# The products with the values one slot later in the latents' cross attention

## The edit

On TensorE the products with the values of slot m - 1 stand in slot m, where those of slot m stood. The last slot's turns kt = 0 and 1 move behind the sixth values (those of slot 5). The values of slot 7 and the output product of the second batch stand behind the loop. The first batch's output product moves from slot 4 to slot 5. ScalarE's copy of bank 4 moves by one slot in the same way.

```diff
-                       4: ([], [("o", 0, 0)], [])}
+                       5: ([], [("o", 0, 0)], [])}
...
                     for kt in range(3) if m < SLOTS - 1 else (2,):
                         c_turn_p(m, kt)
-                    if m == SLOTS - 2:
-                        c_turn_p(m + 1, 0)
-                        c_turn_p(m + 1, 1)
                     for w in second:
...
-                    if m == SLOTS - 1:
-                        pe.wait_ge(c_o, SLOTS - 2)
-                        pe.wait_ge(c_yd, 1)
-                        c_out(1, (0, 1))
-                    c_values(m)
-                    if m == SLOTS - 1:
-                        c_out(1, (2,))
+                    if m > 0:
+                        c_values(m - 1)
+                    if m == SLOTS - 2:
+                        c_turn_p(m + 1, 0)
+                        c_turn_p(m + 1, 1)
                     for w in third:
...
+                pe.wait_ge(c_o, SLOTS - 2)
+                pe.wait_ge(c_yd, 1)
+                c_out(1, (0, 1))
+                c_values(SLOTS - 1)
+                pe.wait_ge(c_o, SLOTS - 1)
+                c_out(1, (2,))
                 pe.wait_ge(S_OF[L1.name].rows, 1)
...
-                    c_o_in(m)
+                    if m > 0:
+                        c_o_in(m - 1)
                     for w in third:
                         c_work(w)
...
+                c_o_in(SLOTS - 1)
```

## What the kernel has to compute

```python
q = l2norm(q) * q_scale
k = l2norm(k) * k_scale
sim = jnp.einsum('bhid,bhjd->bhij', q, k) * SCALE
sim = jnp.where(full_mask, sim, max_neg)
attn = jax.nn.softmax(sim.astype(jnp.float32), axis=-1)
out = jnp.einsum('bhij,bhjd->bhid', attn, v)
out = out.transpose(0, 2, 1, 3).reshape(b, m, INNER)
return layer_norm(out @ Wo, ln_o_w, ln_o_b)
```

## The kernel as it stood

| | |
|---|---|
| median of 3 runs | 209.06 us (209.0 to 209.37) |
| the profiled execution, its own time | 209.44 us |
| its span (slowest core, core 4) | 207.5 us |
| busy in the span: PE / PEld | 178.2 us (86%) / 129.8 us (63%) |
| busy in the span: DVE / ACT / POOL | 132.1 us / 130.0 us / 127.7 us |
| chain of waits by engine | PE 46%, ACT 16%, DVE 14%, POOL 12%, issue 6% |
| products with the values (L954) in the chain | 3% |

### Profiler output for the unedited kernel

How to read it: one execution, slowest core, us unless ns; L and a number is a source line. 1 busy time by engine, 2 the same in 40 slices (tenths; PEclk the granted TensorE clock), 3 DMA queues, 4 the chain that set the end, 5 groups by cost and what they waited for, 6 DMA issues and landing times.

```text
span 207.5 us, 3090 instructions; the slowest of 8 cores (206.4 to 207.5 us)
## 1 busy us (share of the span) xinstructions
PE 178.2 (86%) x955; PEld 129.8 (63%) x955; DVE 132.1 (64%) x347; ACT 130.0 (63%) x291; POOL 127.7 (62%) x144
## 2 busy tenths in 40 slices
PE   1379798889999796999979889799869999999983
PEld 1256676568887465654665465557747788888861
DVE  3459538676566958377873667575588556666562
ACT  3069638999766568698995878841366454454451
POOL 0569974699589746069864499952024955656640
PEclk9995899999999997899999999999999999999999
DMA  5999999500000000000000000000000000000001
GB/s 117 278 272 327 321 322 331 229 0 0 5 0 0 0 3 2 0 2 0 0 3 0 0 0 3 0 2 3 0 0 0 2 3 0 0 0 0 3 0 52
DMA packets 4994, 11.82 MB, mean 57 GB/s; under 512 B 497, under 2 KB 2290, under 8 KB 4850
## 3 DMA queue, kind: packets, MB, share of 16 engines
q1 hardware_dynamic: 4258, 10.07, 15.2%
q0 software_dynamic: 144, 1.18, 1.7%
q10 hardware_dynamic: 576, 0.38, 1.1%
HBM read 11.36 MB, written 0.26 MB: 56 GB/s over the span
## 4 chain that ended last, share of the span: by engine, by line
PE 46%; ACT 16%; DVE 14%; POOL 12%; issue 6%; DMA 2%; POOLq 1%; ACTq 0%; DVEq 0%
PE bank L761 16%; PE bank L773 10%; ACT sc L1234 6%; POOL w_lo L507 4%; DVE sc L1655 4%; POOL h_lo L530 4%; PE bank L954 3%; PE bank L632 3%; DMA first<-in_first 2%; PE bank L745 2%; PE bank L870 2%; ACT sq L1196 2%; PE bank L837 2%; DVE small L1659 2%; PE bank L893 2%
## 5 line engine op out<-in xcount | busy, mean ns | idle before, releaser
L530 POOL TENSOR_TENSOR h_lo<-h,h_hi 128x512 fp32r<-128x512 f32 x38 | 48.7, 1294 | 32.1 <-ACT h_hi L1131 32.0
L507 POOL TENSOR_TENSOR w_lo<-w_raw,w_hi 128x384 fp32r<-128x384 f32 (+1 forms) x40 | 40.5, 1035 | 10.1 <-DVE g L1509 2.9
L1121 ACT ACTIVATE act_t<-bank 128x512 f32<-128x512 f32 (+2 forms) x42 | 23.9, 578 | 25.3 <-PE bank L761 25.3
L1523 DVE TENSOR_TENSOR h<-act_t,bank 128x512 f32<-128x512 f32 x36 | 24.6, 686 | 22.6 <-ACT act_t L1121 22.4
L538 POOL TENSOR_TENSOR sc<-sc,small 128x320 f32<-128x320 f32 x32 | 22.5, 724 | 16.0 <-DVE small L1666 15.6
L1131 ACT CAST h_hi<-h 128x512 fp32r<-128x512 f32 (+2 forms) x42 | 24.7, 595 | 4.3 <-DVE h L1520 2.0
L761 PE MATMUL bank<-xs_hi,w_hi 128*128 128x512 f32 (+1 forms) x68 | 26.9, 396 | 0.0
L761 PE MATMUL bank<-xs_lo,w_hi 128*128 128x512 f32 (+1 forms) x68 | 26.7, 393 | 0.0
L761 PE MATMUL bank<-xs_hi,w_lo 128*128 128x512 f32 (+1 forms) x68 | 26.7, 393 | 0.0
L1534 DVE TENSOR_TENSOR h<-h,bank 128x512 f32<-128x512 f32 x36 | 24.2, 685 | 2.9
L1234 ACT ACTIVATE sc<-sc,small,rqb 128x320 f32<-128x320 f32 x32 | 20.7, 648 | 6.2 <-DVE small L1659 6.1
(11 more groups left out here) (220 smaller groups left out, 345.4 us busy)
## 6 DMA issues: line engine op xcount, KB each, us to landing
w_raw<-in_w SPq DMA_DIRECT2D x7, 576.0 KB, 19.1
w_raw<-in_w SPq DMA_DIRECT2D x8, 384.0 KB, 8.0
sel<-in_sel POOLq DMA_DIRECT2D x1, 1152.0 KB, 12.3
wa_raw<-in_wa SPq DMA_DIRECT2D x2, 384.0 KB, 10.4
w_raw<-in_w SPq DMA_DIRECT2D x1, 573.0 KB, 23.6
x_res<-in_x SPq DMA_DIRECT2D x2, 128.0 KB, 5.3
wA<-in_wA SPq DMA_DIRECT2D x1, 256.0 KB, 3.0
wo<-in_wo SPq DMA_DIRECT2D x1, 256.0 KB, 10.1
```

Source lines behind the costliest of these rows:

```text
L507: return pool.tensor_tensor(lo[:, at:at + width], raw[:, at:at + width], hi[:, at:at + width].bitcast(F32), ALU.subtract)
L530: pool.tensor_tensor(h_lo[0:w, u % HS_BUFS, :], h32[0:w, u % H_BUFS, :], h_hi[0:w, u % HS_BUFS, :].bitcast(F32), ALU.subtract).then_inc(S. ...
L1121: act.activation(act_t[0:w, u % 2, part], a_bank(u)[0:w, part], ACT.Silu).then_inc(S.silu, 1)
L1523: ins_ = dve.tensor_tensor(h, a, b, ALU.mult)
```

## A guess before measuring

No single engine was taken as full; waits alternate between VectorE's masking and ScalarE's exponentials, TensorE mattering where it feeds them. The end coming 1.5 us later, less about 0.2, gave +1.3 us: 210.35 us, range 209.2 to 211.2.

## Timing with the edit

New time over old: 1.0065, so slower.

The changed kernel takes 210.39 us (median; 210.25 to 211.21), against 209.10 us for the kernel before on the same chip (209.0 to 209.37): 1.29 us slower. The ratio is 1.0065, with a 95% interval of 1.0044 to 1.0086. The slowest core's span in the profiled execution went from 207.5 to 208.5 us, on core 4 both times. Medians are over all runs; ratios compare a kernel with the kernel before run beside it, and leave out the runs in which one die was slower at a lower clock.

What follows compares the result with a forecast made beforehand.

Steps and rivals of the forecast that it cites:

- Slots 0 to 2 keep their times.: Slots 0 to 2: times unchanged, since products with the values start there behind other work, not behind their own copies.
- The wait of 0.98 us in slot 3 goes, and the work of slots 5 and 6 comes 0.98 us earlier.: Slot 3: values no longer wait for ScalarE's copy of turned probabilities; slots 5 and 6 come about 0.98 us earlier.
- The 0.38 us in front of the next values: TensorE, ahead of the values after those of slot 3's place: another wait, 0.38 us, goes too.
- The first batch's output product, moved to slot 5, gives it back ahead of the last scores.: Slot 5: the 1.95 us product makes last scores up to 0.6 us later, taken as 0.2; last exponentials gain nothing.
- The last turn starts at 134.6.: End of attention: sixth values, 1.6 us, released by the fifth values' copy, precede the last turn: about 134.6 instead of 134.01.
- The seventh values wait for a copy that stands behind both copies of the last turn, and start at 137.0, a net 1.5 us late.: Bank 4, end: ScalarE's late copy starts seventh values at 137.0 instead of 135.04; later work comes 1.5 us later.
- The sum.: Whole kernel: 1.5 us later at the end, less about 0.2, gives +1.3 us; slower by over 0.2% had chance 0.73.
- double counting: End of attention: about 0.2 us taken off the 1.5 us for what the estimate may count twice.
- The strongest way to the other side,: Slot 5 and end: output product fits a wait, most of 0.98 us reaches the last turn, copies hidden; 208.2 us.

## Looking back

### Why the prediction was right, and where its sizes were off

The attention runs in eight slots, one for each pair of heads of a batch. The values of a slot (the first values are those of slot 0, the eighth those of slot 7) are TensorE's products of its turned probabilities with v. They are written into PSUM bank 4, and ScalarE copies them out of it. The last turn is TensorE's turning of the probabilities of slot 7.

The forecast was 210.35 us, and 210.39 us was measured. **The main cause is the order of ScalarE's copies at the end of the attention**: with the values one slot behind, the single bank 4 that they write can be written again only when ScalarE has copied it, and that copy stood in its list behind both copies of the last turn. The seventh values waited 0.71 us for it. With that one copy put ahead, everything behind came 0.77 us earlier, out of 1.03 us that the changed kernel is late at the last output product, and the ratio to the kernel before went from 1.0065 (1.0044 to 1.0086) to 1.0028 (1.0009 to 1.0047); the intervals overlap a little, so the size rests on the traces. The rest is the last turn, 0.27 us later in the two traces. With the last turn put back ahead of the sixth values it started 20.28 us behind the turn of slot 3, where the kernel before has 20.29 and the changed kernel 20.58.

- *Slots 0 to 2 keep their times.* Right: the turn of slot 3 starts at 113.70 us (before 113.72). With the values of these slots put back without a lag, the time from the first scores to the turn of slot 3 was 27.91 us, as with the lag (27.91) and before (27.92).
- *The wait of 0.98 us in slot 3 goes, and the work of slots 5 and 6 comes 0.98 us earlier.* Right: the second scores of slot 6 start at 122.35 instead of 123.34, 0.99 us earlier. The 0.38 us in front of the next values went too: they start at 123.08 us without a wait.
- *The first batch's output product, moved to slot 5, gives it back ahead of the last scores.* About right in size: the last scores were forecast 0.2 us later and came 0.30 later, and the last exponentials started at 130.75 instead of 130.80, so they gained nothing. But its place ahead of the scores isn't the reason for the late end. With the product moved behind the values, the last scores came 1.64 us earlier and the last turn 0.04. What counts is the amount. From the second scores of slot 6 to the last turn TensorE has two pieces more than before: that product, 1.88 us from start to start, and the values of slot 3, 1.60, which stood ahead of those scores before. Together they are 3.48 us. They fill the 0.38, 0.38 and 1.34 us that TensorE waited there before and the 0.99 us won, 3.09 us; of the difference, 0.27 us shows at the last turn. With 12 of the product's 16 pieces left out (1.35 us), the last turn came 0.79 us earlier and the kernel took 209.59 us (ratio 1.0006); the rest went into the wait of the sixth values for the copy out of bank 4, which was 0.71 us instead of 0.15.
- *The last turn starts at 134.6.* Right in its direction, too large: 134.28, so +0.27 instead of +0.6. The copy of the fifth values was taken as 0.2 us later; it ran at 132.16, where the kernel before has such a copy at 132.21, and the sixth values, which waited 0.15 us for it, started at 132.68.
- *The seventh values wait for a copy that stands behind both copies of the last turn, and start at 137.0, a net 1.5 us late.* The mechanism was right, and the term too large: they start at 136.52. Of the 0.48 us, 0.32 is the last turn's; the rest is in the copies, which overlap (the last began at 135.98 us, while the one ahead of it ended at 136.09), and in the release, 0.15 us instead of 0.2. Against the 135.04 of the kernel before, 136.52 is 1.48 us late; less the third turn, which only changed places (0.49 us from start to start), 1.0 us is left, and 1.03 us arrived at the last output product.
- *The sum.* 1.5 less 0.2 for double counting made 1.3; the traces show 1.03 on the path and the medians 1.29, where the interval of the ratio is 0.44 us to either side. So the time agrees more closely than the terms did, and its last tenths are luck.
- *The strongest way to the other side,* the output product fitting into a wait and the copies hidden, didn't come: TensorE had no wait left between 122.35 us and the sixth values, and the copy out of bank 4 wasn't hidden.

The other part of the change, the last turn behind the sixth values, helps the lagged order: with it undone the kernel took 212.56 us (ratio 1.0143), because ScalarE's copies of that turn then stood 2.58 us for the buffer that the sixth values read.

### What to carry to other kernels

A product that is moved one step behind its inputs' copies loses one wait (0.98 us here) and can take on another, for the buffer it writes (0.71 us here): with a single bank, look for the copy that empties it in the other engine's list and put it ahead of all that waits for later work. Work moved out of a stage that another engine paces isn't free in the stage where it lands: add up the pieces and the waits there before counting the wait that is removed. A product that fills a wait may also be what keeps TensorE's clock up: with none in slot 3 the clock fell on four of eight cores. After taking such a product out, compare the cores, not the median alone.

### What the runs showed of the hardware

TensorE's granted clock fell to half behind two short waits, and only on some cores. With no values in slot 3, TensorE waited 0.66 us, worked 0.81 us and waited 1.77 us. On four of the eight cores the granted clock then went from 1.00 to 0.50: on two of them for about ten us, most of it gapless work, at a price of 3.9 us (24.44 us against 20.56 between the turns of slot 3 and slot 7), on the other two for between 3 and 4 us, at a price of 0.5 to 0.6 us. The other four had the same waits and kept their clock. In the profiled executions of the kernel before and of the changed kernel, the latter with waits of 0.91 and 1.06 us in that stretch, the granted clock is 1.00 on all eight cores from 112 to 140 us. So the waits of that kernel and the falls go together; what decides it on one core is not shown. The Trainium skill, "TensorE: Matmul & The Clock Gate", section "What's actually happening", gives two states of the clock, 1.2 and 2.4 GHz, and says that the point of change from the lower to the higher one varies; the windows at 0.50 and 1.00 agree with the two states, and on the cores of one execution the clock came back after stretches of different length.

A VectorE operation on 128x2 elements with two SBUF inputs takes 0.16 us when GpSimd is idle (at 130.56 us in the changed kernel) and longer when a GpSimd operation is under way: 0.59 us ending at 118.63, where GpSimd's ended at 118.62 (the kernel with no values in slot 3), and 0.72 us ending at 130.04, where GpSimd's ended at 130.02 (the one with a quarter of the output product). Both times the next exponentials waited for it. A reciprocal on as many elements, which has one input, took 0.17 us at 120.09 in the former, with GpSimd at work. The Trainium skill, "GPSIMD Engine Reference", section "1. Specifications", says that GpSimd shares its SBUF interfaces with VectorE and contends with VectorE instructions that have two SBUF inputs; the traces agree, and show that here the small operation ended only when GpSimd's did.
